# A gated second bias as one product of 72 stacked, rounded rows, issued in step 5 of two dense layers

**Profile.** The page is one execution under the profiler, slowest core; times in us unless marked ns, Lnnn a source line. Parts: engine busy times, 40 slices in busy tenths (PEclk is TensorE's granted clock), DMA queues, the critical chain, the costliest instruction groups (busy, mean ns, idle before and its releaser), DMA issues.

```text
span 550.8 us, 8467 instructions
## 1 busy us (share of the span) xinstructions
PE 538.9 (98%) x2824; PEld 448.5 (81%) x2824; DVE 500.7 (91%) x488; ACT 427.1 (78%) x445; POOL 102.0 (19%) x73
## 2 busy tenths in 40 slices
PE   8899999999999999999999999999999999999998
PEld 7787888888788887788888888888967778888887
DVE  6899999988898888899999999999898989989996
ACT  6787888884387879788888888888855297887883
POOL 3054341000000003353353354310000000000000
PEclk9999999999999999999999999999999999999999
DMA  8999999996089876989999999998962479999910
GB/s 310 410 317 426 416 384 364 350 340 235 17 322 353 314 297 230 347 330 334 362 355 350 360 362 335 360 363 343 422 258 77 171 268 377 352 367 365 333 54 20
DMA packets 27562, 170.09 MB, mean 309 GB/s; under 512 B 4785, under 2 KB 5170, under 8 KB 7563
## 3 DMA queue, kind: packets, MB, share of 16 engines
q1 hardware_dynamic: 26788, 168.40, 80.2%
q10 hardware_dynamic: 750, 1.38, 0.7%
HBM read 169.51 MB, written 0.26 MB: 308 GB/s over the span
## 4 chain that ended last, share of the span: by engine, by line
PE 87%; DVE 6%; ACT 2%; issue 1%; POOL 0%; DVEq 0%; ACTq 0%; POOLq 0%
PE pre L735 36%; PE y L735 33%; PE tp L763 6%; PE y L755 3%; PE pre L755 2%; DVE w_lo L1228 2%; PE wt L777 1%; ACT w_hi L435 1%; PE wt L1035 1%; PE ms L790 1%; PE ms L755 1%; PE tp L770 1%; DVE st_halves L1173 0%; PE wt L800 0%; POOL rstd L373 0%
## 5 line engine op out<-in xcount | busy, mean ns | idle before, releaser
L1228 DVE TENSOR_TENSOR w_lo<-raw,w_hi 128x2048 fp32r<-128x2048 f32 x144 | 337.9, 2371 | 23.6 <-ACT w_hi L435 22.6
L435 ACT ACTIVATE w_hi<-raw 128x2048 fp32r<-128x2048 f32 x151 | 286.1, 1917 | 0.0
L508 ACT ACTIVATE hT_hi<-tp 128x512 fp32r<-128x512 f32 x66 | 39.5, 599 | 53.7 <-PE tp L763 53.6
L735 PE MATMUL pre<-w_hi,x_hi 128*128 128x512 f32 x288 | 78.2, 393 | 1.1 <-ACT x_hi L448 1.1
L735 PE MATMUL pre<-w_lo,x_hi 128*128 128x512 f32 x288 | 77.5, 391 | 0.0
L735 PE MATMUL pre<-w_hi,x_lo 128*128 128x512 f32 x288 | 77.2, 390 | 0.0
L735 PE MATMUL y<-w_hi,hT_hi 128*128 128x512 f32 x252 | 73.9, 415 | 0.0
L735 PE MATMUL y<-w_lo,hT_hi 128*128 128x512 f32 x252 | 68.1, 392 | 0.0
L735 PE MATMUL y<-w_hi,hT_lo 128*128 128x512 f32 x252 | 67.6, 390 | 0.0
L735 PEld LDWEIGHTS pre<-w_hi,x_hi 128*128 128x128 f32 x288 | 53.2, 188 | 14.1 <-issue 2.7
L404 POOL PARTITION_BROADCAST bias_wide<-scratch x24 | 50.9, 2120 | 71.5 <-ACT pre L534 65.0
(11 more groups left out here) (381 smaller groups left out, 528.3 us busy)
## 6 DMA issues: line engine op xcount, KB each, us to landing
raw<-in_chunks SPq DMA_DIRECT2D x156, 1024.0 KB, 5.0
bias_wide<-in_L_ffn_b SPq DMA_DIRECT2D x4, 256.0 KB, 11.0
bias_wide<-in_L_ffn_b ACTq DMA_DIRECT2D x4, 256.0 KB, 6.3
side<-in_L_gnn_emb SPq DMA_DIRECT2D x1, 512.0 KB, 3.7
affine<-in_L_ffn_W SPq DMA_DIRECT2D x1, 512.0 KB, 6.3
side<-in_L_ffn_W SPq DMA_DIRECT2D x1, 512.0 KB, 11.1
affine<-in_L_gnn_ln_g SPq DMA_DIRECT2D x2, 256.0 KB, 6.0
affine<-in_L_gnn_ln_b SPq DMA_DIRECT2D x2, 256.0 KB, 6.9
```

The source lines that it names most:

```text
L435: act.activation(w_hi[:, g % SPLIT_SLOTS], raw[:, g % RAW_SLOTS], ACT.Copy).then_inc(w_hi_ready, 4)
L508: act.activation(hT_hi[:, (s - 1) % 2], tp[:].rearrange("p (c n) -> p c n", n=P), ACT.Copy).then_inc(hT_hi_ready, 1)
L735: last = pe.matmul(dst, xs[:, k], ws[:, k], start=start and i == 0, stop=stop and i == len(passes) - 1, skip_group_check=seeded)
L1228: dve.tensor_tensor(w_lo[:, i], raw[:, g % RAW_SLOTS], w_hi[:, i].bitcast(F32), ALU.subtract).then_inc(w_lo_ready, 4)
```

**Starting point.**

| What | Value |
|---|---|
| Median of 3 runs | 552.48 us (552.42 to 552.68) |
| Profiled execution, its own time | 552.5 us |
| Span of the profile | 550.8 us |
| TensorE matmul (PE) busy | 538.9 us, 98% |
| VectorE (DVE) busy | 500.7 us, 91% |
| ScalarE (ACT) busy | 427.1 us, 78% |
| GpSimd (POOL) busy | 102.0 us, 19% |
| Share of PE in the chain that ended last | 87% |
| Moved by DMA | 170.09 MB, mean 309 GB/s |
| Granted TensorE clock | 1.00 |

**Computes.**

```python
# layer 0, gates are the two largest of a softmax over 8 experts
gates = jnp.zeros((T, E)).at[jnp.arange(T)[:, None], top_i].set(top_p)
h = jax.nn.gelu(jnp.einsum('td,edh->teh', xm, W1) + b1[None])
y = jnp.einsum('teh,eho->teo', h, W2) + b2[None]
out = jnp.einsum('te,teo->to', gates, y)
...
# layer 2, leaf_probs come from seven sigmoids, H is 2048
y = jnp.einsum('neh,ehd->ned', h, w2) + b2[None]
out = jnp.einsum('ned,ne->nd', y, leaf_probs)
...
x = x + _L0_gnn_ref(...); x = x + _L0_ffn_ref(...)   # and so on to layer 3
```

**Change tried.**

- b2 becomes a tile of 72 rows: zeros, with the 8 bias rows at rows 0, 32 and 64. ScalarE rounds all of it to fp32r, and VectorE writes the low part into rows 32 to 39. This is done for layer 0 in the first graph part and for layer 2 in the feed-forward part of layer 1.
- The gates are copied three times side by side before they are turned. The turned rows are rounded, and rows 64 to 71 are replaced by their low part.
- The seed is now one fp32r matmul over 72 rows, at the end of step 5 instead of step 3; the addition to X moves along. Steps 0 to 7 of the two layers are unrolled on TensorE and VectorE, and their loops run one turn less.
- The two loads of b2 become six, all issued by SyncE. Several semaphores are merged, and the tile of zeros that opens two banks becomes a part of a tile that is already zero.

```diff
-            small(b2[0:E8, :], A["L2_ffn_b2"], "b2_l2")          # ScalarE, layer 1
...
+                if g == 1:
+                    sp.wait_ge(sm("b2_zero"), 1)
+                    for top in (0, 32, 64):
+                        small(b2[top:top + E8, :], A["L0_ffn_b2"], "b2_in")
...
                 if g == RAW_SLOTS:
+                    sp.wait_ge(sm("b2_split"), 1)
+                    for top in (0, 32, 64):
+                        small(b2[top:top + E8, :], A["L2_ffn_b2"], "b2_in")
...
+            def high_b2(n):
+                act.wait_ge(sm("b2_in"), 48 * n)
+                act.activation(b2_hl[:], b2[:], ACT.Copy).then_inc(sm("b2_hi"), 1)
...
             act.activation(w_hi[:, 0, 0:2], raw[:, 0, 0:2], ACT.Copy).then_inc(w_hi_ready, 2)
+            high_b2(1)
             act.wait_ge(sm("l0g_vT"), 1)
...
             plain_x("l1f", "xt")
+            high_b2(2)
             act.wait_ge(sm("l1f_hT"), 1)
...
-                return pe.matmul(dst, gT[:], b2[0:E8, :], start=True, stop=True)
+                pe.wait_ge(sm("b2_split"), nth("seed", tag))
+                return pe.matmul(dst, gT3[:], b2_hl[:], start=True, stop=True)
...
-                    if s == 3 and seeded:
+                    if s == SEED_AT and it is None and seeded:
                         seed(pipe.tag, wt[0][:]).then_inc(sm("seed"), 1)
...
+            def thrice(tag):
+                dve.tensor_copy(gates3[:, :, 0:E8], gates[:, 0:E8].unsqueeze(1).broadcast_to([P, 3, E8])).then_inc(
+                    sm("gates"), 1)
+
+            def split_gates(tag):
                 dve.wait_ge(sm("gT"), nth("gT", tag))
-                dve.tensor_copy(gT[:], ms[0:E8, 0:P]).then_inc(sm("gTs"), 1)
+                link(dve.tensor_copy(gT3[:], ms[0:SEED_ROWS, 0:P]))
+                low = slice(64, 64 + E8)
+                dve.tensor_tensor(gT3[low, :], ms[low, 0:P], gT3[low, :].bitcast(F32), ALU.subtract).then_inc(
+                    sm("gTs"), 1)
...
                     if s == 3 and seeded:
+                        split_gates(pipe.tag)
+                    if s == SEED_AT and it is None and seeded:
                         dve.wait_ge(sm("seed"), nth("seed", pipe.tag))
-                        dve.tensor_tensor(X[:], X[:], wt[0][:], ALU.add).then_inc(y_summed, 1)
+                        dve.wait_ge(y_summed, pipe.summed + (SEED_AT - 4) // 2 + 1)
+                        link(dve.tensor_tensor(X[:], X[:], wt[0][:], ALU.add))
...
+            dve.memset(b2[:], 0.0).then_inc(sm("b2_zero"), 1)
+            link(dve.memset(gates3[:], 0.0))
+
+            def low_b2(n):
+                rows = slice(32, 32 + E8)
+                dve.wait_ge(sm("b2_hi"), n)
+                dve.tensor_tensor(b2_hl[rows, :], b2[rows, :], b2_hl[rows, :].bitcast(F32), ALU.subtract).then_inc(
+                    sm("b2_split"), 1)
...
+            low_b2(1)
             dve.wait_ge(sm("l0g_zT"), 1)
...
             first_largest(row[:, 0, 0:E8], E8, gates_1[:, 2 * E8:4 * E8]).then_inc(sm("gates"), 1)
+            low_b2(2)
             dve.wait_ge(sm("gates"), nth("gates", "l1f"))
             dve.wait_ge(sm("l1f_pre"), 1)
```

More of the change, by code:

```diff
@@ L33 @@
 HOT_GROUP = 4
+SEED_ROWS = 72
+SEED_AT = 5
 HOTS_AHEAD = 5
@@ L81, in loops, with first_looped @@
     def loops(self):
[L82 to L87, removed]
+        return (self.n - 4) // 4 - (0 if self.lead else 1)
+    def first_looped(self):
+        return 4 if self.lead else 8
+L0F = Pipe("l0f", G_L0F, 16, 2, 0, 0, ACT.Gelu_apprx_tanh, biased=0, widened=0, rounded=2, routed=0)
+L2F = Pipe("l2f", G_L2F, 32, 4, 16, 8, ACT.Gelu, biased=16, widened=16 - WIDE_SLOTS, rounded=2, routed=0)
+L3F = Pipe("l3f", G_L3F, 18, 2, 16 + 32, 8 + 16, ACT.Silu, lead=2)
 COL_HALVES = [slice(0, D // 2), slice(D // 2, D)]
@@ L166, in gnn_ffn_kernel @@
         side = sb("side", [P, KC, 256])
-        b2 = sb("b2", [33, D])
+        b2 = sb("b2", [SEED_ROWS, D])
+        b2_hl = sb("b2_hl", [SEED_ROWS, D], F32R)
         brow = sb("brow", [65, D])
@@ L195, in gnn_ffn_kernel @@
         gates = sb("gates", [P, 16])
-        gT = sb("gT", [E8, P])
+        gates3 = sb("gates3", [P, 3, 32])
+        gT3 = sb("gT3", [SEED_ROWS, P], F32R)
         row = sb("row", [P, 8, E8])
@@ L204, in gnn_ffn_kernel @@
         gates_1 = sb("gates_1", [P, 4 * E8])
-        gT_1 = sb("gT_1", [4 * E8, P], F32R)
+        gT_1 = gT3[0:4 * E8, :]
         warm = sb("warm", [P, 1])
         sel_cols = sb("sel_cols", [P, E8])
-        opener = sb("opener", [1, D], mybir.dt.bfloat16)
+        opener = bias_hl[0:1, 0:D // 2].bitcast(mybir.dt.bfloat16)
         src_hot = raw[:, RAW_SLOTS - 2].rearrange("p c n -> p (c n)").rearrange("p (k n) -> p k n", n=P)
@@ L296, in early_loads @@
                     small(wg0[:], A["L0_ffn_Wg"], "wg0_in")
-                if g == 5:
-                    small(b2[0:E8, :], A["L0_ffn_b2"], "b2_l0")
+                if g == 1:
+                    sp.wait_ge(sm("b2_zero"), 1)
+                    for top in (0, 32, 64):
+                        small(b2[top:top + E8, :], A["L0_ffn_b2"], "b2_in")
                 if g == RAW_SLOTS - 2:
@@ L302, in early_loads @@
                 if g == RAW_SLOTS:
[L303 to L309, removed]
+                    sp.wait_ge(sm("b2_split"), 1)
+                    for top in (0, 32, 64):
+                        small(b2[top:top + E8, :], A["L2_ffn_b2"], "b2_in")
+                    small(wr1[:], A["L1_ffn_Wr"], "small_in")
+                    small(wg2[:], A["L2_gnn_gate_W"], "small_in")
+                    small(rwT[:, 0, :, 0:7], A["L2_ffn_rw"], "small_in")
+                    small(rwT[:, 1], A["L3_ffn_gate_w"], "small_in")
+                    small(rbias[:, 0, :], A["L1_ffn_br"].partition_broadcast(P), "small_in")
+                    small(rbias[:, 1, 0:E4], A["L2_gnn_gate_b"].partition_broadcast(P), "small_in")
+                    small(rbias[:, 2, 0:7], A["L2_ffn_rb"].partition_broadcast(P), "small_in")
                     for i, name in enumerate(("L1_gnn_b1", "L1_gnn_b2")):
-                        small(brow[32 * i:32 * i + 1, :], A[name].rearrange("(a n) -> a n", a=1), "brow_in")
-                    small(brow[64:65, 0:E8 * H1], A["L1_ffn_b1"].rearrange("(a e) n -> a (e n)", a=1), "brow_in")
+                        small(brow[32 * i:32 * i + 1, :], A[name].rearrange("(a n) -> a n", a=1), "small_in")
+                    small(brow[64:65, 0:E8 * H1], A["L1_ffn_b1"].rearrange("(a e) n -> a (e n)", a=1), "small_in")
                     small(affine[:, 0], A["L1_gnn_gamma"].partition_broadcast(P), "affine_l1")
                     small(affine[:, 1], A["L1_gnn_beta"].partition_broadcast(P), "affine_l1")
-                    small(affine[:, 2:4], A["L1_ffn_W2"], "l1f_w2")
+                    small(affine[:, 2:4], A["L1_ffn_W2"], "affine_l1")
                     small(l3w1[:], A["L3_gnn_W1"], "l3_small_in")
@@ L367, in _ @@
                       allow_small_or_imprecise_dtypes=True).then_inc(sm("consts"), 1)
-            pool.memset(opener[:], 0.0).then_inc(sm("opener"), 1)
             def inv_std(tag):
@@ L512, in pipeline @@
                     step(s)
-                loops = pipe.loops() - (1 if pipe.biased is not None else 0)
+                loops = (pipe.n - 4) // 4 - (1 if pipe.biased is not None else 0)
                 with act.Fori(0, loops) as it:
@@ L585, in _ @@
                 small(l2_bias_row(e), A["L2_ffn_b1"][e:e + 1, :], "l2_bias_in")
-            act.wait_ge(sm("l1f_w2"), 16)
+            act.wait_ge(sm("affine_l1"), 48)
             act.activation(w2_hi, affine[:, 2:4], ACT.Copy).then_inc(sm("w2_hi"), 1)
@@ L791, in logits, with turn_gates3 @@
                 last.then_inc(sm("logits"), 1)
-            def turn_gates(tag, n):
+            def turn_gates3(tag):
                 pe.wait_ge(sm("gates"), nth("gates", tag))
-                pe.transpose(ms[0:n, 0:P], gates[:, 0:n], ident[:]).then_inc(sm("gT"), 1)
+                pe.transpose(ms[0:SEED_ROWS, 0:P], gates3[:].rearrange("p a n -> p (a n)")[:, 0:SEED_ROWS],
+                             ident[:]).then_inc(sm("gT"), 1)
             def seed(tag, dst):
                 pe.wait_ge(sm("gTs"), nth("gTs", tag))
-                return pe.matmul(dst, gT[:], b2[0:E8, :], start=True, stop=True)
+                pe.wait_ge(sm("b2_split"), nth("seed", tag))
+                return pe.matmul(dst, gT3[:], b2_hl[:], start=True, stop=True)
             def pipeline(pipe, router, seeded, between=None):
@@ L824, in step @@
                     if s == 3 and seeded:
-                        turn_gates(pipe.tag, E8)
+                        turn_gates3(pipe.tag)
                     if 1 <= s <= pipe.n:
@@ L848, in step @@
                         between(s)
-                for s in range(4):
+                first = pipe.first_looped()
+                for s in range(first):
                     step(s)
                 with pe.Fori(0, pipe.loops()) as it:
-                    for s in range(4, 8):
```

(49 more changed lines are left out.)

**Outcome.** About level: a run takes 0.38% less time than it did.

| What | Before | After |
|---|---|---|
| Median | 552.5 us (11 runs) | 550.87 us (11 runs, 550.4 to 551.22) |
| Ratio after to before | | 0.9962, 95% interval 0.995 to 0.9975 |
| Span of the profile | 550.8 us | 548.7 us |

The medians differ by 1.6 us. The measured ratio says 0.38% faster, and its interval says between 1.4 us and 2.8 us. Kernels with plain fp32 seeds have some executions with a mean granted clock of 0.994 to 0.997 that take 1 to 3 us longer, and their medians contain them.

The account below looks back on a forecast made before the run. The prediction took TensorE to set the pace of both dense layers, its matmuls gapless at full clock. From 552.5 us it took 2.1 us for cheaper seeds and added 0.1 us of leak: 550.5 us, range 549.6 to 551.5.

Parts of the forecast that it names:

- The price of the old product: TensorE, layers 0 and 2: the plain fp32 seed costs 1.55 us and 1.16 us, with the slower pass behind it.
- The price of the new product: TensorE, both layers: one fp32r matmul, a quarter of a pass, 0.23 us, say 0.3 with the change of operands.
- What the place brings: The new seed's gates were turned two steps earlier, so nothing waits; counted within savings of 1.25 us and 0.86 us.
- The work that fills two waits: Low part of b2, first graph part and layer 1: 0.65 us just fills each wait; up to 0.1 us leaks each.
- VectorE's lead holds the small copies: Steps 1 and 3: copies add some 0.6 us a layer; VectorE's lead of nearly 6 us is expected to hold them.
- The sum: Whole kernel: 552.5 us less 2.1 us for the seeds, plus 0.1 us of leak, gives 550.5 us.
- The rival that the prediction named: Early b2 loads land late and hold ScalarE, losing over 2 us: 553.2 us; slower by over 0.2% had chance 0.04.

**Why the prediction was right, and which step of it failed.**

- **The main cause is the kind of product.** The gated bias was two plain fp32 matmuls with 8 rows on TensorE, which sets the pace; it is now one fp32r matmul with 72 rows. With that product put back into the old step 3 alone the kernel took 550.99 us, against 550.87 us with the whole change and 552.4 to 552.7 us before (three medians). Issued four more times in each of the two layers, the new product cost 0.23 us each (552.72 us).
- **The price of the old product.** The prediction took 1.55 us for layer 0 (product, wait for the turned gates, slower pass behind it) and 1.16 us for layer 2 out of distances between starts. Comparing the starts of equal products in the two traces gives 1.58 us and 1.27 us. Layer 2 was 0.11 us too low, most of it the late start of that product (0.09 us), which was left out. It belongs to the product and not to the place: moved to step 5 the plain product started 1.00 us and 1.01 us behind the start of the last pass too, where the next product usually follows at 0.92 us.
- **The price of the new product.** It took 0.3 us each, a quarter of a four-matmul pass and a little for the change of operands; measured 0.29 us and 0.30 us. "FP8 and Floating Point Precision" of the Trainium skill says in "TensorE Precision Notes" that a true fp32 product takes 4 passes through the array. The traces agree: in rows of equal products a plain one takes 0.885 us and a rounded one 0.235 us, a ratio of 3.8.
- **What the place brings.** The prediction said that nothing waits in step 5, and that holds, but the wait saved is only about 0.3 us in layer 0 and nothing in layer 2. The plain product moved to step 5 alone made the kernel slower, 555.76 us, and in the one traced execution, which had the full clock (552.9 us), no faster.
- **The work that fills two waits.** The prediction let up to 0.1 us leak out of each. In the first graph part VectorE's low part took 0.68 us, and in layer 1 as well:

```profile
15.45 0.68 DVE L1399 TENSOR_TENSOR b_hl<-b,b_hl 8x512 fp32r<-8x512 f32 x1
16.16 0.29 DVE L1455 COPY agg<-tp 128x128 f32<-128x128 f32 x1
...
140.70 0.68 DVE L1399 TENSOR_TENSOR b_hl<-b,b_hl 8x512 fp32r<-8x512 f32 x1
141.42 0.42 DVE L1541 SCALAR_TENSOR_TENSOR h<-pre,gates 128x256 f32<-128x256 f32 x1
```

  Each is followed at once by the operation that had waited, with no idle time left, and across layer 1 the lead of the kernel after over the kernel before shrinks by 0.02 us (1.21 to 1.19 us). With the rounded product in step 3, whose trace had the same clock start as the trace before (8.08 us), the first product of layer 0 came 0.04 us later. So 0.02 to 0.04 us leaked, and not 0.1.
- **The step that failed: VectorE's lead holds the small copies.** The prediction put this at nothing, as VectorE splits two chunks ahead. In step 3 of layer 0 the trace after shows TensorE waiting for the low part of a chunk, and 0.56 us are lost there. The lead in these first steps was 0.2 us (a split ended at 38.33 us before, and TensorE used it at 38.54 us) and not the nearly 6 us of two chunks, as VectorE is hardly ever idle in them. The copies are the smaller part of the loss: without product and copy 0.33 us were lost at the same place, so about 0.2 us go to the threefold copy of the gates and the wait for the gates' end that it needs. The larger part came without the change as well. A VectorE split that began while a GpSimd broadcast was running took 2.75 us instead of 2.28 us, and the trace before happened to have its first broadcast 2.5 us later:

```profile
30.11 2.75 DVE L1246 TENSOR_TENSOR w_lo<-raw,w_hi 128x2048 fp32r<-128x2048 f32 x1
```

  With the plain product moved and no copy 0.60 us were lost there, and with the copy moved behind the split 0.78 us. In both a small operation of the gates took 0.87 us instead of 0.23 us, so the loss differs between traces by more than the copy is worth.
- **The sum.** Predicted 552.5 - 2.1 + 0.1 = 550.5 us; measured 550.87 us. The two traces add up to -2.26 us for the exchange of the products, +0.56 us for the loss in step 3, -0.48 us for the clock, which got to full speed 1.0 us earlier in the traced execution after (7.07 against 8.08 us), and +0.08 us for all else, together the -2.10 us between the spans. That they come so near to the forecast is in part luck: a loss that it did not have and a gain by chance nearly cancel. The medians give 1.6 us, with an interval of 1.4 to 2.8 us. They differ from the exchange by about as much as a loss like that in step 3; how often it and the early clock fall on either kernel is open.
- **The rival that the prediction named** (late loads of b2 that stop ScalarE) did not come: ScalarE rounded b2 in 0.61 us and was idle for 0.94 us behind it. It did wait later, for the wide bias rows, but off TensorE's path, and the kernel with nothing but the plain product moved, whose loads of b2 are as before, has a like wait of 1.30 us. The kernel after:

```profile
13.72 0.61 ACT L551 ACTIVATE b_hl<-b 72x512 fp32r<-72x512 f32 x1
15.27 0.28 ACT L580 ACTIVATE h<-ms 128x128 f32<-128x128 f32 x1 [0.94 <-PE ms L916]
...
19.73 1.12 ACT L545 ACTIVATE pre<-bias_wide 128x512 f32<-128x512 f32 x2 [1.44 <-DMA bias_wide<-in_L_ffn_b]
```

**What to carry to other kernels.**

Where TensorE sets the pace, a small fp32 product is dear out of proportion: look at the distance from its start to that of the product behind it. High and low parts of both operands stacked along the rows make it one fp32r matmul (0.24 us for 1.05 us here), and the rounding can go into waits of other engines if each piece is no longer than the wait. A lead of two chunks by the program's order can be 0.2 us in time: read it from the end of the producer and the start of its user. Before a row of one trace is blamed on a change, look whether kernels without the change show it too: 0.5 us at the start and 0.3 of the 0.56 us in step 3 were of that kind.

**What was not expected of the hardware.**

Plain fp32 matmuls with 8 rows can be followed by a fall of the granted clock though TensorE is never idle. With five such products in a row, in the one execution traced, the clock stood at half for 3.4 us behind them in layer 0 and for 6.8 us from amid them in layer 2, while the profile shows TensorE busy throughout. The 72-row fp32r product issued as often left the mean clock at 0.999 or 1.0 in all ten executions; whether the few rows or the type makes the difference was not tried. With a single plain product in step 5 five of six executions had a mean granted clock of 0.994 to 0.997 and took 1.5 to 3.3 us more than the sixth. The kernel before has it too, in some: 6 of its 27 executions beside the experiments lie at 0.994 to 0.997, with 553.6 to 555.1 us. No execution of the five kernels without plain seeds (11, 5, 7, 6 and 10 of them) is below 0.999. "TensorE: Matmul & The Clock Gate" of the Trainium skill says in "What's actually happening" that the clock is set by how busy TensorE has been of late. By the busy time that the profile shows, these two falls do not agree with it, and the measurement decides. Not every fall is of this kind: a third in the same trace (6.8 us from 25.0 us) came ahead of the first plain product, in a wait of TensorE. That the falls lie at the plain products in the untraced executions is therefore inferred and not shown. By the counts the change also removes a risk that the medians hardly show.
